# Decoder layer on one core: experts from parts, late query and key pieces moved into the attention slots, whole-array matmuls in rows

## The chip, the cores and the metric

The kernel runs on 1 core of a Trainium2 chip. The number is device time in microseconds (us) of one execution, from the median of several. PE is TensorE (PEld its weight loads), DVE VectorE, ACT ScalarE, POOL GpSimd, SP the engine that here only issues DMAs. PSUM has 8 banks of 512 f32 columns.

## The reference, cut to what matters

One decoder layer on 2048 rows of 256, all in f32: single-head attention, 16-head cross attention over 1601 rows of context, then a block of 16-head self attention and a mixture of 8 experts.

```python
x = x + attn(layernorm(x))                       # one head, 256 wide
x = x + xattn(layernorm(x), ctx)                 # 16 heads of 16, 1601 keys
# the last block
q, k, v = x @ Wq + bq, x @ Wk + bk, x @ Wv + bv  # 16 heads of 16, 2048 keys
ctx = softmax(q @ k.T / 4) @ v
x = x + layernorm(ctx @ Wo + bo, g1, be1)
gate_probs = softmax(x @ Wg + bg)
top_vals, top_idx = top_k(gate_probs, 2)
all_out = einsum('bsd,edf->bsef', x, We) + bexp  # all 8 experts
moe_out = sum(top_vals[..., None] * picked)
x = x + layernorm(moe_out, g2, be2)
```

## The kernel before, in words

Everything lies on the 128 partitions: 2048 rows are 16 tiles of 128 or 4 chunks of 512. Four programs run one after the other, each in its own block: the one-head attention (until about 290 us), `heads_layer("c", ...)` for the cross attention (to 967), `heads_layer("s", ...)` for the self attention (to 1769), and the expert stage.

**A heads layer.** The heads go in 4 groups of 4. Before the groups comes a prologue, whose order of work is the list `plan`: row transposes (`T`, in layer s also `C`), projections of queries and keys (`Q`, `K`), values (`V`), output products of the layer before (`O`), and "units". A `Q` or `K` piece `(what, n, m)` makes chunk n for heads 8m to 8m+7. PE multiplies, ACT adds the bias into `F`, DVE cuts off the low bits (`top`, line 930), POOL takes the rest (`rest`, line 798), and SP stores both parts to DRAM (`store`) and loads them back (`load_k`, `load_q`) in the layout of the attention: 3 x 16 rows of parts for each head, so that one 48-row float32r matmul gives an f32 score. Pieces with m = 0 serve groups 0 and 1, pieces with m = 1 (the list `second`) groups 2 and 3.

A **unit** (line 1048) is a 48-row matmul of 128 queries against a quarter of the keys, whose only use is its maximum: DVE reduces it (line 873). 64 units give the maxima of one chunk of queries for 4 heads. They use three PSUM banks in turn, so PE runs at most three units ahead of DVE. The prologue has 84 of them, a "turn" among them (a transpose of the maxima, from which `minus_max` on SP writes rows into `Q`).

After the prologue a group has 52 **slots** in layer c and 64 in layer s (a slot is 128 keys by 512 queries): 4 score matmuls (line 1140), exponentials on ACT (line 1010), products with the values (line 1162, matmuls of 32 columns), and 4 or 5 units of a later chunk. All of these use a part of PE's rows or columns. Whole-array matmuls (line 1122, `whole`, 128x128 by 128x512, f32, the result not used) are put into the last units of the prologue, `WARM` = 4 of them.

An f32 matmul of the program is two MATMUL records in the trace, a float32r one is one record.

**The expert stage.** After the output products and a layernorm, DVE makes a gate of 4 tiles (a chain of small operations, lines 1366 to 1390), PE makes for each tile of 128 rows and pair of experts a product of 512 columns (line 1536, an "M" item: two f32 matmuls), and DVE adds the two weighted halves up (line 1404, 8 a tile). At each fourth tile stand a transpose of the gate weights (line 1525) and two items with the expert bias (line 1530), whose copy by ACT (line 1489) the sums of the next tiles begin with. The order is the list `units` of this stage.

## Time and profile before

| | us |
|---|---|
| median of 3 runs | 1970.9 |
| lowest, highest | 1936.38, 2009.2 |
| the profiled execution, its own time | 1942.76 |
| its span, first to last instruction | 1940.9 |
| mean granted PE clock in it | 0.951 of full |

The page gives busy shares of the span: PE 96%, PEld 48%, DVE 75%, ACT 57%, POOL 11%. Matmul records overlap, so PE's busy share is no measure of how near the engine is to its peak. A granted clock of 1.00 is the full clock of 2.4 GHz, 0.50 the lower level of 1.2 GHz.

### The profile page before, as it was taken

The numbers are of one execution on the slowest core, as the hardware profiler recorded it, in microseconds if no ns is written. First come the engines' busy times: TensorE is split into PE (matmuls) and PEld (weight loads), VectorE is DVE, ScalarE is ACT, GpSimd is POOL, SyncE is SP. The second block draws the span as 40 slices with busy tenths as digits, with TensorE's granted clock in tenths as the row PEclk, the third lists the DMA queues.
The fourth block names the chain that finished last, engine by engine and source line by source line (L and its number), as shares of the span: only waits on it lengthen the run. The fifth ranks groups of instructions, "written<-read, shape, count | busy, mean of one in ns | idle before, by whom it ended". The sixth has DMA issues, their size and how long they took to land. (4 is left out here: it accounts for less than half of the span.)

```text
span 1940.9 us, 33056 instructions
## 1 busy us (share of the span) xinstructions
PE 1861.6 (96%) x13716; PEld 923.3 (48%) x13716; DVE 1454.4 (75%) x2778; ACT 1096.9 (57%) x1238; POOL 219.2 (11%) x408
## 2 busy tenths in 40 slices
PE   7999999899999999999889899999999999999898
PEld 4888884344444444444354233333333333335343
DVE  4333335567999999999256599999999999943777
ACT  3122222145777777777822178878778888885111
POOL 3011102500000000000022300000000000001511
PEclk9999999757999999999989599999999999999899
DMA  4000003402012012110014330113023011001000
GB/s 151 1 1 1 1 0 108 130 1 37 16 35 43 21 25 44 22 24 2 1 54 124 94 42 10 26 26 47 13 42 42 10 26 26 1 2 44 1 17 28
DMA packets 38725, 65.01 MB, mean 33 GB/s; under 512 B 9192, under 2 KB 18672, under 8 KB 37872
## 3 DMA queue, kind: packets, MB, share of 16 engines
q1 hardware_dynamic: 38576, 62.90, 15.1%
q8 instruction: 108, 1.77, 0.4%
q14 instruction: 41, 0.34, 0.1%
HBM read 44.39 MB, written 17.96 MB: 32 GB/s over the span
## 5 line engine op out<-in xcount | busy, mean ns | idle before, releaser
L873 DVE TENSOR_REDUCE arena_h<-PS 128x1 f32<-128x402 f32 (+1 forms) x2048 | 1160.8, 627 | 129.3 <-PE PS L1048 119.3
L1010 ACT ACTIVATE arena_h<-PS 128x1024 f32<-128x1024 f32 (+1 forms) x928 | 926.9, 1024 | 302.4 <-PE PS L1140 302.2
L1162 PE MATMUL PS<-arena_h 128*32 128x256 f32 (+1 forms) x7424 | 605.1, 400 | 9.1 <-ACT arena_h L965 6.1
L1140 PE MATMUL PS<-Q,KA 50*128 50x512 f32 (+1 forms) x1856 | 553.8, 452 | 3.3 <-ACT arena_h L1010 2.7
L1048 PE MATMUL PS<-KB,Q 48*128 48x402 f32 (+1 forms) x1024 | 355.0, 459 | 27.6 <-DVE arena_h L873 18.5
L1048 PE MATMUL PS<-KA,Q 48*128 48x402 f32 (+1 forms) x1024 | 344.7, 433 | 0.0
L1140 PEld LDWEIGHTS PS<-Q,KA 50*128 50x128 f32 (+1 forms) x1856 | 244.0, 188 | 142.6 <-issue 124.0
L1162 PEld LDWEIGHTS PS<-arena_h 128*32 128x32 f32 (+1 forms) x7424 | 149.9, 109 | 293.4 <-issue 200.2
L1048 PEld LDWEIGHTS PS<-KB,Q 48*128 48x128 f32 x1024 | 159.2, 197 | 202.1 <-DVE arena_h L873 137.5
L1048 PEld LDWEIGHTS PS<-KA,Q 48*128 48x128 f32 x1024 | 155.2, 188 | 148.2 <-DVE arena_h L873 98.7
L821 POOL TENSOR_TENSOR arena_h<-arena_h,cuts 128x16 f32<-128x16 f32 x32 | 7.1, 223 | 1057.7 <-DVE arena_h L877 1057.7
L1536 PE MATMUL PS<-arena_f 128*128 128x512 f32 x256 | 114.8, 602 | 0.0
L454 PE MATMUL PS<-arena_a 128*128 128x256 f32 x512 | 113.1, 379 | 0.0
L431 PE MATMUL PS<-kP,qs 128*128 128x512 f32 x384 | 103.9, 407 | 0.3 <-ACT kP L364 0.3
L454 PEld LDWEIGHTS PS<-arena_a 128*128 128x128 f32 x512 | 97.1, 190 | 13.7
L1404 DVE SCALAR_TENSOR_TENSOR arena_f<-PS,arena_f 128x256 f32<-128x256 f32 x128 | 61.8, 483 | 27.0 <-ACT arena_f L1489 20.2
L375 ACT ACTIVATE arena_a<-PS,nbias 128x2048 f32<-128x2048 f32 x16 | 31.5, 1969 | 82.6 <-DVE nbias L303 82.6
L381 ACT ACTIVATE arena_a<-PS 128x512 f32<-128x512 f32 x32 | 19.2, 599 | 98.9 <-PE PS L445 98.9
L1536 PEld LDWEIGHTS PS<-arena_f 128*128 128x128 f32 x256 | 48.0, 192 | 56.1 <-issue 54.5
L431 PEld LDWEIGHTS PS<-kP,qs 128*128 128x128 f32 x384 | 67.6, 189 | 12.8 <-issue 1.1
L883 DVE RECIPROCAL arena_h<-PS 128x16 f32<-128x16 f32 x32 | 8.1, 253 | 84.6 <-PE PS L1061 84.6
L987 ACT ACTIVATE arena_h<-PS,bcol 128x512 f32<-128x512 f32 (+1 forms) x32 | 21.3, 665 | 88.1 <-PE PS L1090 55.7
(148 smaller groups left out, 1063.0 us busy)
## 6 DMA issues: line engine op xcount, KB each, us to landing
Q<-c_q_parts SPq DMA_DIRECT2D x96, 64.0 KB, 2.5
Q<-s_q_parts SPq DMA_DIRECT2D x96, 64.0 KB, 2.9
KA<-s_k_parts SPq DMA_DIRECT2D x48, 128.0 KB, 4.7
KB<-s_k_parts SPq DMA_DIRECT2D x18, 256.0 KB, 9.0
c_q_parts<-arena_h SPq DMA_DIRECT2D x8, 512.0 KB, 2.8
s_k_parts<-arena_h SPq DMA_DIRECT2D x8, 512.0 KB, 3.1
s_q_parts<-arena_h SPq DMA_DIRECT2D x8, 512.0 KB, 2.9
KB<-c_k_parts SPq DMA_DIRECT2D x18, 200.1 KB, 6.4
```

Source lines behind the costliest of these rows:

```text
L375: act.activation(P1[:, :], S, ACT.Exp, bias=nbias[:, par:par + 1], scale=D ** -0.5, accum_out=rs[:, par:par + 1]).then_inc(exp_s, 1)
L381: act.activation(PT[:, par, 4 * j:4 * j + 4, :], PS[:, 4 + j % 2, :].rearrange("p (a b) -> p a b", a=4), ACT.Copy).then_inc(pta_s, 1)
L431: mm = pe.matmul(PS[:, n, :], qs[:, par, of_q, c, :].bitcast(F32R), kP[:, of_k, c, n * CH:(n + 1) * CH].bitcast(F32R), start=((of_q, of_k, ...
L454: mm = pe.matmul(PS[:, 6 + par, 0:D], PT[:, par, k, :], V1[:, k, :], start=(k == 0), stop=(k == NT - 1))
L873: dve.tensor_reduce(mxs[:, slot, row, k:k + 1], bank[:, 0:quarter], AX.X, ALU.max).then_inc(md_s, 1)
L987: act.activation(F[:, j % 2, 0:size], bank_of(e)[:, 0:size], ACT.Identity, bias=bcol[:, col:col + 1]).then_inc(act_s, 1)
L1010: act.activation(PX[0:rows, i % 2, 2 * pair:2 * pair + 2, :], PS[0:rows, 2 * pair:2 * pair + 2, :], ACT.Exp, scale=DH ** -0.5).then_inc(ex ...
L1048: pe.matmul(bank[:, 0:quarter], Q[at:at + ROWS, q % NCH, pair, tile * P:(tile + 1) * P].bitcast(F32R), source[at:at + ROWS, pair, lo:lo + ...
L1140: mm = pe.matmul(PS[0:rows, 2 * pair + half, :], KA[r, pair, kt * P:kt * P + rows].bitcast(F32R), Q[r, c, pair, :].bitcast(F32R), start=Tr ...
L1162: mm = pe.matmul(PS[32 * h:32 * h + 32, 6, at], VG[0:rows, kt, h, :], PX[0:rows, i % 2, 2 * (h % NPAIR) + h // NPAIR, at], start=(kt == 0 ...
L1404: ins = dve.scalar_tensor_tensor(MO[:, t, :], PS[:, u % 8, k * D:(k + 1) * D], small["wt"][:, t, 2 * e + k:2 * e + k + 1], MO[:, t, :], AL ...
L1536: mm = pe.matmul(bank, YT[:, c, i * P:(i + 1) * P], We[:, c, 2 * m:2 * m + 2, :].rearrange("p e f -> p (e f)"), start=(c == 0), stop=(c == ...
```

## The change

1. The `second` pieces leave the prologue. One of them is put at the end of slots 3, 9, 15, ... 45 of group 0, as an entry of the ring of three banks that the units use; DVE's and POOL's part follows four ring entries later.
2. The parts are kept in DRAM by head, `[H, 2, DH, N]`. A load is 4 DMAs where it was 6, a store 2 where it was 1 (the upper part goes as soon as DVE has it).
3. The whole-array matmuls: 4 in a row (`FILL`) before the first unit of the prologue, 6 in a row (`WARM`) after its last unit.
4. Experts by three float32r products of parts (top x top, top x rest, rest x top) instead of one f32 product. The weights are loaded and split in the last group of layer s: DVE (`experts_top`, after the last units), then POOL. The inputs are split in the expert stage, 512 columns at a time: DVE makes the upper part (`input_top`), ACT copies it, POOL makes the rest (`input_rest`).
5. The addition of the bias row `RBE2` to `xres` moves from the expert stage to POOL's work at the start of layer s.

```diff
-WARM = 4
+WARM = 6
+FILL = 4
...
-LOADS = 2 * len(K_PARTS)
+LOADS = 4
...
+            burst = lambda n, first: [("whole", first + i, 0) for i in range(n)]
             if cross:
                 plan = rows_of("T", 0) + [("Q", 0, 0)] + [("K", n, 0) for n in range(NCH)] + v_late[:3]
+                plan += burst(FILL, 0)
...
-                late += second
                 plan += weave(unit[:UNITS], late)
             else:
...
+                plan += burst(FILL, 0)
                 plan += weave(unit[:16], rows_of("T", 2) + [("K", 2, 0)] + rows_of("T", 3) + [("K", 3, 0)])
-                plan += weave(unit[16:UNITS], [("Q", n, 0) for n in range(1, NCH)] + v_late + second)
-            plan += unit[UNITS:UNITS + 8] + [("turn", 0, 0)]
-            plan += weave(unit[UNITS + 8:], [("whole", i, 0) for i in range(WARM)])
+                plan += weave(unit[16:UNITS], [("Q", n, 0) for n in range(1, NCH)] + v_late)
+            plan += unit[UNITS:UNITS + 8] + [("turn", 0, 0)] + unit[UNITS + 8:] + burst(WARM, FILL)
...
+            PIECE_AT, PIECE_EVERY, LATER = 3, 6, 4
+            piece_slots = {PIECE_AT + PIECE_EVERY * k: k for k in range(len(second))}
...
+                for half in range(2):
+                    at = half * HALF
+                    for to_rows, parts in ((rows_in(to, at, 2), slice(0, 2)),
+                                           (rows_in(to, at + 2 * DH, 1), slice(0, 1))):
+                        sp.dma_start(to_rows[:, :, lo:hi],
+                                     heads_of(kscr, parts, g, half)[:, :, lo:hi]).then_inc(loaded, 16)
...
+                        for part in range(2):
+                            sp.wait_ge(p3_s if part else p2_s, j + 1)
+                            sp.dma_start(scr[m * H // 2:(m + 1) * H // 2, part, :, at:at + size],
+                                         PRT[:, j % NPRT, part, 0:size]).then_inc(st_s[j % NPRT], 16)
...
+                    if not cross:
+                        for t in range(NT):
+                            pool.tensor_tensor(xres[:, t, :], xres[:, t, :], brow[:, RBE2, :],
+                                               ALU.add).then_inc(xb_s, 1)
...
+                def input_rest(n):
+                    for m in range(DC):
+                        pool.wait_ge(fsem["ytop"], DC * n + m + 1)
+                        pool.tensor_tensor(YP[:, n % 2, 1, m].bitcast(F32R), YT[:, m, n * CH:(n + 1) * CH],
+                                           ytop[:, n, m], ALU.subtract).then_inc(fsem["yrest"], 1)
+
                 for g in range(NCH):
+                    if g == 2:
+                        input_rest(0)
                     pool.wait_ge(fsem["y"], g + 1)
                     pool.tensor_tensor(xres[:, r, :], xres[:, r, :], hA[:, r, :], ALU.add).then_inc(fsem["res"], 1)
-                    pool.tensor_tensor(xres[:, r, :], xres[:, r, :], brows4(RBE2), ALU.add).then_inc(fsem["res"], 1)
...
+                input_top(0)
                 gate(0)
...
-                        for c in range(DC):
-                            mm = pe.matmul(bank, YT[:, c, i * P:(i + 1) * P],
-                                           We[:, c, 2 * m:2 * m + 2, :].rearrange("p e f -> p (e f)"),
-                                           start=(c == 0), stop=(c == DC - 1))
+                        steps = [(of_y, of_w, c) for c in range(DC) for of_y, of_w in ((0, WeHi), (0, WeLo), (1, WeHi))]
+                        for k, (of_y, of_w, c) in enumerate(steps):
+                            mm = pe.matmul(bank, YP[:, i // 4 % 2, of_y, c, i % 4 * P:(i % 4 + 1) * P].bitcast(F32R),
+                                           of_w[:, c * NCH + m].bitcast(F32R),
+                                           start=(k == 0), stop=(k == len(steps) - 1))
```

What the change does to PE's order in the prologue of layer c, shown around its last third. Before (units are the rows at line 1048, key and query projections those at 1084 and 1090, a whole-array matmul 1122, the first score 1140):

```order
L1048 MATMUL PS<-KB,Q 128x402 x3
L1090 MATMUL PS<-hT,W 128x512 x2
L1048 MATMUL PS<-KB,Q 128x402 x11
L1055 MATMUL PS<-ident,arena_h 128x128
L1048 MATMUL PS<-KB,Q 128x402
L1122 MATMUL PS<-W,ident 128x512
L1048 MATMUL PS<-KB,Q 128x402 x3
L1122 MATMUL PS<-W,ident 128x512
```

And the same stretch now (units at 1146, projections 1191, values 1216, whole-array matmuls 1223, scores 1241):

```order
L1216 MATMUL PS<-Wkv,CTXO 128x256 x4
L1146 MATMUL PS<-KB,Q 128x402 x5
L1174 MATMUL PS<-ident,hA 128x128 x4
L1146 MATMUL PS<-KB,Q 128x402 x5
L1191 MATMUL PS<-hT,W 128x512 x2
L1146 MATMUL PS<-KB,Q 128x402 x12
L1153 MATMUL PS<-ident,arena_h 128x128
L1146 MATMUL PS<-KB,Q 128x402 x12
L1223 MATMUL PS<-W,ident 128x512 x6
L1241 MATMUL PS<-Q,KA 128x512 x3
```

Between two other items stand now 5 units where there were 3, the eight last projections are gone, and the whole-array matmuls have nothing between them. In layer s there are 4 or 5 units between items where there were 2 or 3.

PE in layer c, group 0, at the end of slot 3, where the first of the moved pieces (line 1185) now stands between the slot's last unit and the scores of slot 4:

```order
L1263 MATMUL PS<-arena_h 32x256 x4
L1146 MATMUL PS<-KB,Q 128x402
L1185 MATMUL PS<-CTXO,Wkv 128x512 x2
L1241 MATMUL PS<-Q,KA 128x512 x3
L1146 MATMUL PS<-KB,Q 128x402
```

POOL in the expert stage, after the four small chains of the first layernorm: the split of the first inputs (line 1421) stands behind two additions to `xres` (line 1430):

```order
L1411 TENSOR_TENSOR arena_h<-mv,rstd 128x4
L1413 TENSOR_SCALAR arena_h<-arena_h 128x4
L1430 TENSOR_TENSOR xres<-xres,hA 128x1024 x2
L1421 TENSOR_TENSOR KA<-hT,CTXO 128x512 x2
L1430 TENSOR_TENSOR xres<-xres,hA 128x1024 x2
```

Before, the same place had two additions for each of the four row groups and no split.

## Rows read from the trace of the kernel before

**Rows 1.** The page's slices: granted PE clock in 40 equal parts, 9 is full.
```profile
PEclk9999999757999999999989599999999999999899
```

**Rows 2.** Windows: length, busy us (instructions) by engine, PE clock, DMA share, GB/s.
```profile
386.80:460.00 73.20, 73.19 (x403) 31.55 (x399) 44.34 (x84) 33.13 (x36) 0.88 (x4) 0.50 0.16 23
460.00:533.20 73.20, 73.20 (x693) 35.00 (x685) 69.63 (x141) 53.81 (x59) 1.76 (x8) 1.00 0.05 13
1102.70:1116.00 13.30, 13.25 (x71) 5.09 (x67) 9.43 (x15) 7.03 (x7) 0.00 (x0) 0.51 0.01 1
```

**Rows 3.** PE timeline, prologue of layer c: start, length, instructions, idle before.
```profile
300.90 7.60 PE L1115 MATMUL PS<-Wkv,CTXO 128*128 128x256 f32 x24
309.52 0.42 PE L1048 MATMUL PS<-KB,Q 48*128 48x402 f32 x1 [1.01 <-DMA KB<-c_k_parts]
...
313.52 3.76 PE L1090 MATMUL PS<-hT,W 128*128 128x512 f32 x4
...
348.49 1.98 PE L1090 MATMUL PS<-hT,W 128*128 128x512 f32 x4
...
363.46 1.67 PE L1048 MATMUL PS<-KB,Q 48*128 48x402 f32 x3 [8.06 <-DVE arena_h L873]
...
375.33 2.08 PE L1122 MATMUL PS<-W,ident 128*128 128x512 f32 x2
...
386.75 1.05 PE L1140 MATMUL PS<-Q,KA 50*128 50x512 f32 x4
```

**Rows 4.** PE timeline, prologue of layer s.
```profile
1004.76 0.79 PE L1048 MATMUL PS<-KB,Q 48*128 48x512 f32 x1 [4.69 <-DMA Q<-s_q_parts]
...
1023.39 3.52 PE L1090 MATMUL PS<-hT,W 128*128 128x512 f32 x4
...
1077.95 1.39 PE L1048 MATMUL PS<-KB,Q 48*128 48x512 f32 x2 [8.71 <-DVE arena_h L873]
1079.27 3.78 PE L1090 MATMUL PS<-hT,W 128*128 128x512 f32 x4
1082.98 1.22 PE L1048 MATMUL PS<-KB,Q 48*128 48x512 f32 x3
...
1102.72 0.63 PE L1140 MATMUL PS<-Q,KA 50*128 50x512 f32 x2
```

**Rows 5.** DVE timeline in both prologues: reductions of units, and a `top`.
```profile
323.32 4.58 DVE L873 TENSOR_REDUCE arena_h<-PS 128x1 f32<-128x402 f32 x9 [1.19 <-PE PS L1048]
...
362.50 0.43 DVE L930 TENSOR_SCALAR arena_h<-arena_h 128x512 int32<-128x512 int32 x1 [10.07 <-DMA c_k_parts<-arena_h]
...
1086.22 4.27 DVE L873 TENSOR_REDUCE arena_h<-PS 128x1 f32<-128x512 f32 x7
```

**Rows 6.** POOL timeline, layer c: the same operation one group apart.
```profile
580.35 0.22 POOL L821 TENSOR_TENSOR arena_h<-arena_h,cuts 128x16 f32<-128x16 f32 x1 [21.24 <-DVE arena_h L877]
...
720.08 0.22 POOL L821 TENSOR_TENSOR arena_h<-arena_h,cuts 128x16 f32<-128x16 f32 x1 [21.23 <-DVE arena_h L877]
```

**Rows 7.** PE timeline: float32r products of the first stage, then expert stage.
```profile
45.37 5.73 PE L431 MATMUL PS<-kP,qs 128*128 128x512 f32 x24 [0.29 <-ACT kP L364]
...
1807.80 1.01 PE L1525 MATMUL PS<-ident,arena_f 128*8 128x128 f32 x4 [9.39 <-DVE arena_f L1390]
...
1830.49 12.26 PE L1536 MATMUL PS<-arena_f 128*128 128x512 f32 x28
1842.59 0.60 PE L1525 MATMUL PS<-ident,arena_f 128*8 128x128 f32 x4
...
1875.28 0.60 PE L1525 MATMUL PS<-ident,arena_f 128*8 128x128 f32 x4
```

**Rows 8.** Expert stage, DVE timeline: a gate step, the first sums of tile 8.
```profile
1798.02 2.00 DVE L1379 TENSOR_TENSOR arena_f<-arena_f 128x32 f32<-128x32 f32 x1
...
1879.42 4.12 DVE L1404 SCALAR_TENSOR_TENSOR arena_f<-PS,arena_f 128x256 f32<-128x256 f32 x8 [5.14 <-ACT arena_f L1489]
```

**Rows 9.** POOL: an addition to `xres` (timeline), and `rest` over the span (groups by line).
```profile
1797.59 2.37 POOL L1318 TENSOR_TENSOR xres<-xres,hA 128x1024 f32<-128x1024 f32 x1
...
L798 POOL TENSOR_TENSOR arena_h<-arena_h 128x512 f32<-128x512 f32 x30 | 38.1, 1273 | 120.9 <-DVE arena_h L930 120.9
```

More of the change, by code:

```diff
@@ L644, in heads_layer @@
                 elif what == "turn":
-                    sp_plan.append(("rows", 0, 0))
+                    sp_plan += [("load", len(split) - len(second) - 1, 0), ("rows", 0, 0)]
                 elif what in "KQ":
@@ L679, in slot_turned @@
                     entries.append(("out", outs[i]))
+                if first and i in piece_slots:
+                    entries.append(("piece", piece_slots[i]))
                 return entries
@@ L694, in heads_layer, with sync_of @@
             assert rings["first"][-3:] == rings["middle"][-3:]
+            first_dve, first_pool, waiting = [], [], []
+            for r, (what, n) in enumerate(rings["first"]):
+                if waiting and r >= waiting[0][0] + LATER:
+                    j = waiting.pop(0)[1]
+                    first_dve.append(("top", j, 0))
+                    first_pool.append(("rest", j, 0))
+                if what == "piece":
+                    waiting.append((r, len(split) - len(second) + n))
+                    continue
+                first_dve.append((what, n, r))
+                if what == "unit" and n % UNITS == UNITS - 1:
+                    first_pool.append(("minus", n // UNITS, 0))
+            assert not waiting
+            def sync_of(g):
+                todo = [(turn_slot(q), "rows", q) for q in range(1, 5)]
+                if g + 1 < NG:
+                    todo += [(turn_slot(1) + 1, "lower keys", 0), (3 * KT + aq[0][1], "upper keys", 0),
+                             (NCH * KT, "upper keys", 1)]
+                    todo += [((c + 1) * KT, "queries", c) for c in range(NCH)]
+                if g == NG - 1 and not cross:
+                    todo += [(2 * KT, "experts", 0)]
+                if g == 0:
+                    todo += [(i + 2, "store", len(split) - len(second) + k) for i, k in piece_slots.items()]
+                return sorted(todo)
             def ring_bank(kind, r):
@@ L712, in bank_free, with copies @@
                     pe.wait_ge(mc_s, chunks + n + 1)
+                elif what == "piece":
+                    pe.wait_ge(act_s, sum(1 for e in prep if e[0] != "O") + n + 1)
                 else:
                     pe.wait_ge(un_s, chunks + n + 1)
+            def copies(n):
+                return sum((min(hi, keys // P) > lo) + (hi > keys // P) for lo, hi in aq[:n])
             with nc.Block() as block:
@@ L889, in entry, with experts_top @@
                                               ALU.mult).then_inc(un_s, 1)
+                    def experts_top():
+                        dve.wait_ge(we_in, 32)
+                        for n in range(NE):
+                            dve.tensor_scalar(WeT[:, n].bitcast(I32), WeR[:, n].bitcast(I32), TOP, None,
+                                              ALU.bitwise_and).then_inc(we_top, 1)
                     def group(g, kind):
                         for r, (what, n) in enumerate(rings[kind]):
+                            if not cross and kind == "last" and (what, n) == ("out", NCH - 1):
+                                experts_top()
                             entry(kind, r, what, n, g * NCH * UNITS, g)
@@ L949, in _ @@
                             last_rows()
-                    group(0, "first")
+                    for what, n, r in first_dve:
+                        if what == "top":
+                            top(n)
+                        else:
+                            entry("first", r, what, n, 0, 0)
                     for g in range(1, NG - 1):
@@ L1017, in group @@
                                 sums(chunks + i // KT - 1)
+                            if kind == "first" and i in piece_slots:
+                                k = piece_slots[i]
+                                r = rings[kind].index(("piece", k))
+                                biased(second[k], PS[:, ring_bank(kind, r), :], len(prep) + k + 1)
                     group(0, "first")
@@ L1062, in entry, with piece @@
                             mm.then_inc(ut_s, 1)
+                    def piece(kind, r, n):
+                        bank_free(pe, kind, r, 0, 0)
+                        projection(second[n], PS[:, ring_bank(kind, r), :])
                     def transposes(e):
@@ L1184, in group @@
                             for what, n in turned:
[L1185 removed]
+                                if what == "piece":
+                                    piece(kind, r, n)
+                                else:
+                                    entry(kind, r, what, n, base, g)
                                 r += 1
```

192 lines of the change are left out of this document (112 added, 80 removed).

## The prediction

> **What bounds the kernel.** I read the page's slices first. PE has work in nearly every slice, so the question is at which clock. The row of granted clocks [rows 1] dips in three places: the start of layer c, the start of layer s (each of slices of 48.5 us), and a little at the start of the expert stage. I then cut those places into windows. In the first 73.2 us of layer c's slots PE is busy without a gap and its clock is 0.50: 403 matmul records. The next 73.2 us, the same kind of slots at 1.00, hold 693 [rows 2]. So the same work takes 1.72 times as long at the low clock, and nothing in the instructions of those slots ends it; it ended at 460. In layer s the low stretch of slots is 13.3 us [rows 2].
>
> The timelines say what the engine did before. In both prologues PE stands idle for more than 8 us: 8.06 and 8.71 [rows 3, 4]. The release came from DVE, which itself waited 10.07 us for a store of parts [rows 5], so that the stores and loads of the second pieces behind one another on SP's queue are the cause. After the idle time a dense pair of f32 matmuls takes 3.6 to 3.8 us instead of 1.98 [rows 3, 4], and with four whole-array matmuls put singly between units the clock was still low at the first score.
>
> In full-clock slots PE is the bound (73.20 of 73.20 busy, DVE 69.63 [rows 2]). In the expert stage it is PE too: from one transpose of gate weights to the next it takes 32.7 us, the sixteen M items at 12.1/7 = 1.73 us being 27.7 of it [rows 7]; DVE waits 5.14 us in each such block [rows 8].
>
> **The sum**, against the profiled execution's own 1942.8 us (its span is 1940.9). That execution is near the fastest of the three; the median, 1970.9, is 28 us above it. The stretches of low clock are the only part of this profile without a fixed cause for its end, and I take the spread to be theirs. I make no term of those 28 us.
>
> *Layer c, prologue.* The first unit is at 309.5 after 1.0 us of waiting, the dense matmuls end at 308.5. Four whole-array matmuls take 4 x 0.99 us (a 128x512 f32 product is 1.98/2 at the full clock, 2.08 at the low one [rows 3]), so the first unit comes at 312.5. Then 64 units with 13 items among them (6 transposes, 3 queries, 4 values), 5 units to an item. DVE needs 4.58/9 = 0.51 us for a unit [rows 5]. A transpose item hides behind DVE: 5 x 0.51 = 2.5 us each, 15 in all. A dense item of 1.9 (query) to 2.4 us (values, 8 records at 7.60/24) leaves DVE with three filled banks, and about 1.6 us pass until PE is through the next five units: 3.5 to 3.9 us each, 25 in all (the last value item is half). End of the 64 units: 352.5. Between dense items the array now sees less work than before (1.9 of 3.5 us, it was 1.9 of 2.5), and the transposes bring 5 us with none. At 313.52, after such a stretch, a query item took 3.76 instead of 1.98; I allow this for all three: +5. The 20 units of the tail are DVE's, 10 us: 368. The six whole-array matmuls in a row: 6.0 us at the full clock, 12.5 at the low one. The tail before them is units alone, so they start low; dense stretches of 3.5 to 4 us raised the clock at 313.5 and at 1023.4, and a little more gives 8.4. First score at 376.5, it was 386.75 [rows 3]: **-10**. The stall of 8.06 us goes with the pieces; late next is nothing on SP, whose queue then holds the last first-half query load and four small row copies.
>
> *Layer s, prologue.* The four whole-array matmuls fit into the 4.69 us wait for the queries [rows 4], so they are free; without that wait they would cost 4. Until 1023.4 the work is the same; two DMAs less a load, -1. Then 48 units with 11 items of 1.9 us. DVE needs 4.27/7 = 0.61 a unit; with 4.4 units between, an item and its units take 1.9 + 1.4 = 3.3: 36.5 us, end at 1059. Low-clock allowance again +5. Tail 20 x 0.61 = 12.2, row of six 8.4: first score at 1084.5, it was 1102.7 [rows 4]: **-18**. The stall of 8.71 us and eight items with their units are in this.
>
> *The pieces in the slots.* PE is the bound there, so each piece costs its 1.98 us [rows 3]: in layer c seven and one of 65 columns, **+14.7**; in layer s eight, **+15.8**. The bounds are 0 (if PE has slack after all) and 3.8 (at the low clock). ACT's bias copy, DVE's `top` of 0.43 [rows 5] and POOL's 1.27 [rows 9] lie beside PE's work: DVE has 3.6 us free in 73 and stands during the piece itself. If that cover were gone, 8 x 0.43 = 3.4 us a layer. Behind SP's waits for the first piece's two stores, in slot 5, stand row copies that are due some seven slots later. The added `RBE2` rows keep POOL busy about 9.5 us (4096 columns at 2.37 for 1024 [rows 9]) at the beginning of layer s; the first rest may come some 2 us late, and nobody waits for it.
>
> *The clock in the slots.* I expect six whole-array matmuls in a row to raise the clock, and the slots to keep it: from 460 to the end of layer c and from 1116 to the end of layer s they kept it with the same instructions [rows 1]. Layer c: 73.2 x (1 - 403/693) = **-30.6**. Layer s: 13.3 x 0.42 = **-5.6**.
>
> The Trainium skill (TensorE: Matmul & The Clock Gate, section "Why this matters for your kernels") says that it is enough to keep TensorE busy without pauses to have the full clock. The trace disagrees, since 73 us of PE without a gap stayed at 0.50. By that rule the row of six would change nothing in the slots, and the sum would lack its clock terms (the second case below).
>
> *Experts.* An M item becomes six float32r matmuls. 24 of them in a row take 5.56 us to the next instruction [rows 7], 0.232 each: 1.39 for 1.73, 0.34 x 64 = 22 us less on PE. A block of four tiles goes from 32.7 to 27.3 on PE. DVE has at most 27.6 of work in a block (32.7 less the 5.14 it waits) and gets two tops of 0.43, so up to 28.4. DVE becomes the bound; I take 28, and three blocks gain 4.7 each: -14. The start is later: the M items of tile 0 wait for POOL's rests, which stand behind two additions of 2.37 and take 1.27 each [rows 9]: 1797.6 + 7.3 = 1804.9, where three items had been done in the shadow of the gate. The gate itself ends some 2 us sooner, because its steps of 2.00 us [rows 8] end with POOL's additions and these are fewer. Three items at a low clock after 12 us of idling, then the transposes: +2. Together **-12** (bounds 0 and -20). Splitting the weights lies in the last 50 us of layer s, where DVE has no units left, and POOL's last two rests end well before 1805: 0.
>
> Sum: -10 - 18 + 14.7 + 15.8 - 30.6 - 5.6 - 12 = -46, that is **1897**.
>
> **Other ways it could go.**
> - *A, the rows do not set the clock.* It stays low in the first slots as in this profile, or falls again after a few of them: +36, **1933**. For it: why the slots stayed low for 73 us and then rose is not in the trace. Against: the clock was up again behind the dense items at 313.5 and 1023.4, and each piece in the slots is another such item.
> - *B, the thinned-out prologues run at the low clock throughout.* Every dense item takes 1.9 us more: 7 in layer c (14) and 11 in layer s (21), less the 10 allowed: +25, **1922**. For it: 369 to 386, when units dominate, is low. Against: three units between items kept it.
> - *C, the experts gain nothing*, because DVE's chain of sums and the wait for the bias copies last as long as before: +12, **1909**.
> - *D, slower than before.* The slots keep the low clock through the whole first group. A group of layer c is 139.7 us [rows 6] at the full clock, and 0.72 x 139.7 = +101: **1998**; with layer s as well (64 slots at layer c's 2.69 us are 172, +124) **2122**. The place is the first score after the six matmuls; it decides if they leave the clock low and the eight pieces fail too. A dense pair at 1079.27 did leave it low: the three units of 512 columns behind it took 1.22 [rows 4], 0.41 each, and 512 columns at 1.2 GHz are 0.43. Against: six in a row are three times as long.
>
> **Chances.** Forecast 0.56, A 0.19, B 0.10, C 0.08, D 0.07. A measurement of this kernel tells 2% from no change: 1931.5 and 2010.3 are the marks. Faster: 0.56 + 0.10 + 0.08 and 0.07 of A, 0.81. Slower: both layers low, 0.04. Within 2%: 0.15. The range: downwards no low-clock allowance (-10), rows that rise at once (-5), experts at -20 (-8), some of the pieces hidden (-6): 1868. Upwards A with a few us of B: 1940. That leaves out D, the upper part of A and a little below, less than 2 in 10.
>
> **What would show it.** Granted clock 1.00 from the first slots of both layers; first score near 376 and, counted from the start of layer s, 18 us sooner; chunks with pieces about 2 us longer for each piece they hold; no wait over 5 us on PE in the prologues; M items at 1.39 us with DVE's wait for the bias copy under 1 us and blocks under 29 us. I am wrong if the slots after the rows of six are at 0.50, if the prologue's query items take 3.8 us, or if a piece costs a slot far more than 2 us.

## The result, and the profile after

| | median of all executions | fastest to slowest | profiled execution (span) |
|---|---|---|---|
| before | 1966.2 us (20) | 1935.0 to 2133.4 | 1942.8 (1940.9) |
| changed | **1944.8 us** (20) | 1907.5 to 1956.1 | 1910.6 (1908.8) |

The ratio of the two is **0.990, interval 0.985 to 0.994**: about 1% faster, which counts as no change at 2%. The forecast was 1897 in a range of 1868 to 1940, so it missed by 48 us and the range by 5. (The ratio leaves out executions more than 1.5% above the fastest of their kernel, so the long tail of the kernel before is in its median and not in the ratio.) The median of the kernel before is 1966.2 here, where the prediction had 1970.9 from three executions.

Two things are seen in the executions of the changed kernel. The tail from 1991 up, which nine of the twenty of the kernel before are in, is gone. And the profiled execution is one of the two fastest of twenty: six lie at 1927 to 1934 and twelve at 1945 to 1956. The page, of one of these two (in this and all later blocks, lines between those shown are left out):

```profile
span 1908.8 us, 33331 instructions
PE 1825.6 (96%) x13868; PEld 946.1 (50%) x13868; DVE 1460.2 (76%) x2794; ACT 1099.9 (58%) x1246; POOL 246.8 (13%) x444
PEclk9999999699999999999999899999999999999899
```

Against [rows 1] the dip in the two slices behind layer c's first score is gone, and one slice of each prologue is left. By stages, from the same marks in both traces (first score and first transpose of layer s on PE, last reciprocal of the attention on DVE, end of the span), in us:

| stretch | before | changed | difference | forecast |
|---|---|---|---|---|
| start to first score, layer c | 386.75 | 380.52 | -6.2 | -10 |
| layer c's slots, to the start of layer s | 581.6 | 568.3 | -13.3 | -15.9 |
| start of layer s to its first score | 134.4 | 117.0 | -17.3 | -18 |
| layer s's slots, to the last reciprocal | 666.5 | 681.0 | +14.5 | +10.2 |
| from there to the end | 171.7 | 161.9 | -9.8 | -12 |
| sum | 1940.9 | 1908.8 | -32.1 | -45.7 |

The timeline of PE in layer c's prologue (start, length, instructions) answers to [rows 3]:

```profile
309.67 3.70 PE L1223 MATMUL PS<-W,ident 128*128 128x512 f32 x8
336.98 3.31 PE L1191 MATMUL PS<-hT,W 128*128 128x512 f32 x4
357.50 3.29 PE L1191 MATMUL PS<-hT,W 128*128 128x512 f32 x4
373.19 7.41 PE L1223 MATMUL PS<-W,ident 128*128 128x512 f32 x12
380.52 0.74 PE L1241 MATMUL PS<-Q,KA 50*128 50x512 f32 x4
```

The row of six is the fourth line. The two query items ahead of it take 3.3 us instead of 1.98: the thinned prologue fell to the low clock, and the row found it low. No wait above 0.52 us is left among the units, where there was one of 8.06. In layer s (it answers to [rows 4]) two DMA waits are left, of 1.82 and 3.97 us, and the stall of 8.71 is gone; the last line is a moved piece at 1.98 us:

```profile
984.59 0.50 PE L1146 MATMUL PS<-KB,Q 48*128 48x512 f32 x1 [1.82 <-DMA Q<-s_q_parts]
1000.63 0.79 PE L1146 MATMUL PS<-KB,Q 48*128 48x512 f32 x1 [3.97 <-DMA KB<-s_k_parts]
1057.84 8.11 PE L1223 MATMUL PS<-W,ident 128*128 128x512 f32 x12
1075.70 1.98 PE L1191 MATMUL PS<-hT,W 128*128 128x512 f32 x4
```

So in this execution the change does what it was forecast to do, 14 us short. What this profile cannot say is why that execution is rare. The mean granted clocks of the others point at the answer: 0.975 and 0.977 in the two fastest, 0.959 to 0.964 in the six at 1927 to 1934, 0.948 to 0.955 in the twelve at 1945 to 1956.

### The profile page after: what moved, and what is told of

Its sections match the earlier page's. It is cut to its first block and busy times, and to the rows that moved or that the text cites. A ratio compares the mean times of both kernels' runs of the same rounds, so it can differ in the third digit from the quotient of the medians.

```text
span 1908.8 us, 33331 instructions
## 1 busy us (share of the span) xinstructions
PE 1825.6 (96%) x13868; PEld 946.1 (50%) x13868; DVE 1460.2 (76%) x2794; ACT 1099.9 (58%) x1246; POOL 246.8 (13%) x444
## 5 line engine op out<-in xcount | busy, mean ns | idle before, releaser
L1263 PE MATMUL PS<-arena_h 128*32 128x256 f32 (+1 forms) x7424 | 589.3, 391 | 9.2 <-ACT arena_h L1059 6.3
L1241 PE MATMUL PS<-Q,KA 50*128 50x512 f32 (+1 forms) x1856 | 541.4, 443 | 3.2 <-ACT arena_h L1104 2.9
L1241 PEld LDWEIGHTS PS<-Q,KA 50*128 50x128 f32 (+1 forms) x1856 | 237.1, 183 | 152.1 <-issue 133.6
L1666 PE MATMUL PS<-KB,KA 128*128 128x512 f32 x256 | 87.3, 410 | 16.7 <-POOL KA L1421 16.6
L860 POOL TENSOR_TENSOR arena_h<-arena_h 128x512 f32<-128x512 f32 (+1 forms) x32 | 38.9, 1217 | 308.6 <-DVE arena_h L1020 308.6
L1523 DVE SCALAR_TENSOR_TENSOR arena_h<-PS,arena_h 128x256 f32<-128x256 f32 x128 | 61.8, 483 | 12.5 <-ACT arena_h L1614 8.5
L310 DVE COPY arena_a<-PS 128x512 f32<-128x512 f32 x32 | 22.1, 691 | 59.9 <-PE PS L446 59.9
```

The costliest lines, as they stand in the source:

```text
L310: dve.tensor_copy(PT[:, par, 4 * j:4 * j + 4, :], PS[:, 4 + j % 2, :].rearrange("p (a b) -> p a b", a=4)).then_inc(ptd_s, 1)
L860: pool.tensor_tensor(PRT[:, j % NPRT, 1, 0:size], F[:, j % 2, 0:size], PRT[:, j % NPRT, 0, 0:size], ALU.subtract).then_inc(p3_s, 1)
L1241: mm = pe.matmul(PS[0:rows, 2 * pair + half, :], KA[r, pair, kt * P:kt * P + rows].bitcast(F32R), Q[r, c, pair, :].bitcast(F32R), start=Tr ...
L1263: mm = pe.matmul(PS[32 * h:32 * h + 32, 6, at], VG[0:rows, kt, h, :], PX[0:rows, i % 2, 2 * (h % NPAIR) + h // NPAIR, at], start=(kt == 0 ...
L1523: ins = dve.scalar_tensor_tensor(MO[:, t, :], PS[:, u % 8, k * D:(k + 1) * D], small["wt"][:, t, 2 * e + k:2 * e + k + 1], MO[:, t, :], AL ...
L1666: mm = pe.matmul(bank, YP[:, i // 4 % 2, of_y, c, i % 4 * P:(i % 4 + 1) * P].bitcast(F32R), of_w[:, c * NCH + m].bitcast(F32R), start=(k = ...
```

## Experiments

The kernels of one group ran on one chip, each group on another, beside 23, 31 and 12 executions of the kernel before: medians 1965.2, 1965.3 and 1947.9, all between 1929 and 2167. All experiments start from the changed kernel unless another is named.

### First group: is it the clock, and whose doing is it?

**same_again.** The changed kernel once more, to profile another of its executions.

> The changed kernel once more, for the spread of its executions and one more profile. Theory 1 (the typical execution loses time in the thinned-out prologues): times again in groups near 1908, 1930 and 1950; in a profile that is not of the fastest group the dense items of a prologue (query or value items) take 3.6 to 3.9 us instead of 1.98, and the slots are at the full clock. Theory 2 (the typical execution loses it in the first slots): the windows after the row of six show a clock of 0.50 for 20 us or more.

Median 1946.7 (1920.6 to 1956.4, 12 executions). This profile is a typical one, span 1950.1. PE's timeline from the row of six on (the line at 401.91 is the first moved piece):

```profile
379.07 8.04 PE L1223 MATMUL PS<-W,ident 128*128 128x512 f32 x12
390.19 0.64 PE L1263 MATMUL PS<-arena_h 128*32 128x256 f32 x8
391.33 1.08 PE L1263 MATMUL PS<-arena_h 128*32 128x256 f32 x8
401.91 3.22 PE L1185 MATMUL PS<-CTXO,Wkv 128*128 128x512 f32 x3
463.93 1.12 PE L1159 MATMUL PS<-ident,arena_h 128*128 128x128 f32 x4
464.84 2.38 PE L1185 MATMUL PS<-CTXO,Wkv 128*128 128x512 f32 x3
```

The same eight matmuls take 0.64 and then 1.08. The windows of 2 us tell when (length, busy us and instructions of PE, PEld, DVE, ACT and POOL, **granted clock**, DMA share, GB/s):

```profile
386.00:388.00 2.00, 2.00 (x10) 0.86 (x8) 0.00 (x0) 0.41 (x1) 0.00 (x0) 1.00 0.00 0
388.00:390.00 2.00, 1.25 (x8) 0.60 (x7) 2.00 (x4) 2.00 (x3) 0.00 (x0) 1.00 0.00 0
390.00:392.00 2.00, 2.00 (x22) 0.70 (x18) 1.74 (x5) 1.36 (x2) 0.00 (x0) 0.81 0.00 0
392.00:394.00 2.00, 2.00 (x11) 1.26 (x7) 0.96 (x3) 0.48 (x1) 0.00 (x0) 0.50 0.04 8
```

The row did raise the clock. It fell again some 4 us behind the row, in the first two slots, after two microseconds in which PE was busy for 1.25 only; then it stayed at 0.50, with PE busy without a gap, until transposes and a piece came one behind the other at 464. Two pieces before that, at 401.91 and 432.73, had not raised it. One_product, below, has the same slots, and its profile the same stretch (0.50 from 391 to 466), so the fall is in two profiles. What decides between such an execution and the fast one is not shown: the fast one has the same thin slots and nearly the same two waits (0.49 and 0.26 us, here 0.48 and 0.27) and kept the clock. The same stretch as one window, first of this execution, then of the one shown with the result:

```profile
392.00:466.00 74.00, 74.00 (x369) 30.74 (x365) 39.65 (x76) 29.16 (x32) 3.42 (x6) 0.50 0.17 37
```

```profile
392.00:466.00 74.00, 74.00 (x642) 34.87 (x646) 63.31 (x129) 52.01 (x59) 5.95 (x12) 1.00 0.23 51
```

From layer c's first score to layer s this execution needs 599.2 us, the other 568.3: **30.9 us**, which is the -30.6 of the forecast's clock term, not gained. The other stretches are within 8 us of that one's (layer c's prologue 6.5 longer, expert stage 161.8).

**no_rows.** The added rows taken out; four whole-array matmuls singly between units, as before.

```
-FILL = 4
+FILL = 0
-            plan += ... + unit[UNITS + 8:] + burst(WARM, FILL)
+            plan += weave(unit[UNITS + 8:], [("whole", i, 0) for i in range(4)])
```

> The changed kernel with the whole-array matmuls as before: none ahead of the first unit, four put singly into the last units. Theory 1: the rows cost 4 + 2 us and decide the clock of the first slots; without them layer c's first slots are at 0.50 until a moved piece or chance ends it, so 15 to 40 us slower than the changed kernel, with a longer tail of times (2000 and more). Theory 2 (the rows do nothing, the moved pieces raise the clock): the same time as the changed kernel within 5 us.

Median 1938.0 (1933.9 to 1962.0, 12 executions), 9 us better than with the rows in the same group, but never as fast as the 1907 to 1921 that the kernel with rows reaches at times. The ratios to the kernel before, 0.998 (0.992 to 1.003) without the rows and 0.993 (0.987 to 1.000) with them, do not tell the two apart. So the 15 to 40 us more and the tail that theory 1 expected did not come. The slots start at 0.50, and the clock rises at the end of the first moved piece, 3.22 us at 406.76 (timeline, then windows); in same_again a piece of the same length did not do it:

```profile
406.76 3.22 PE L1186 MATMUL PS<-CTXO,Wkv 128*128 128x512 f32 x3
```

```profile
400.00:405.00 5.00, 5.00 (x31) 2.22 (x27) 2.70 (x5) 2.25 (x3) 0.00 (x0) 0.50 0.01 3
410.00:415.00 5.00, 5.00 (x40) 2.10 (x38) 3.48 (x8) 3.76 (x5) 1.27 (x1) 0.91 0.03 6
```

**before_rows.** The kernel before with the rows of four and six, nothing else.

```
-WARM = 4
+WARM = 6
+FILL = 4
+                plan += [("whole", i, 0) for i in range(FILL)]     # both layers
-            plan += weave(unit[UNITS + 8:], [("whole", i, 0) for i in range(WARM)])
+            plan += unit[UNITS + 8:] + [("whole", FILL + i, 0) for i in range(WARM)]
```

> The kernel before with only the whole-array matmuls of the change: four in a row ahead of the first unit, six in a row after the last. Theory 1: the long low-clock stretch of layer c's first slots (31 us in its profile) goes and the tail of times above 2000 with it, so its profile is near 1910 + 10 and its median 25 us or more under the kernel before. Theory 2: the same as the kernel before, a few us slower in its fast executions for the six extra products (about 6 us).

Median 1934.2 (1908.7 to 1986.4, 6 executions), ratio 0.988 (0.979 to 0.997): the rows alone are worth at least as much as the whole change, and are as unreliable. In the profiled execution the clock fell within 6 us of the first score (389.33) and came back at 440, though this kernel has no piece in its slots. The last whole-array work before that was a transpose of 0.48 us at 435.93:

```profile
390.00:395.00 5.00, 4.24 (x30) 1.33 (x26) 3.93 (x8) 3.65 (x4) 0.00 (x0) 0.76 0.01 3
430.00:440.00 10.00, 10.00 (x59) 3.96 (x54) 5.75 (x11) 4.14 (x5) 0.00 (x0) 0.50 0.01 3
440.00:450.00 10.00, 10.00 (x99) 4.57 (x91) 9.19 (x19) 7.48 (x9) 0.00 (x0) 0.98 0.97 130
```

**pieces_back.** The second pieces back in the prologues, rows kept.

```
+                late += second
-                plan += weave(unit[16:UNITS], [("Q", n, 0) for n in range(1, NCH)] + v_late)
+                plan += weave(unit[16:UNITS], [("Q", n, 0) for n in range(1, NCH)] + v_late + second)
-            piece_slots = {PIECE_AT + PIECE_EVERY * k: k for k in range(len(second))}
+            piece_slots = {}
```

> The changed kernel with the second pieces back in the prologue, everything else as changed (rows, layout, experts by parts). My sum gives the move -10 - 18 + 6 (allowances and rows apart) against + 14.7 + 15.8, so near nothing or some us slower than the changed kernel: 0 to +8 in the fastest executions. If the thinned-out prologues are what the typical execution loses (theory 1), this kernel, whose prologues are denser, has a median equal to or below the changed kernel's (1945). Theory 2: it has the spread of the kernel before, since no dense piece stands in its slots.

Six executions: 1884.5, 1909.7, 1932.5, 1932.9, 1966.2, 2156.8. The best is 23 us below the changed kernel's best, and the tail is back. The profiled one (span 1964.4) is the mechanism of rival D for one layer, though not its full price: the clock fell at about 389 and stayed at 0.50 to 577, most of layer c's first group, without a gap on PE. Layer c's slots take 630.2 us, 74 more than dense_back's below; rival D had 101.

```profile
390.00:576.00 186.00, 186.00 (x1027) 78.82 (x1027) 109.58 (x209) 81.01 (x87) 2.65 (x12) 0.50 0.07 14
580.00:590.00 10.00, 10.00 (x104) 4.84 (x100) 9.86 (x20) 7.55 (x9) 0.00 (x0) 1.00 0.26 61
```

It came back some 3 us behind a row of transposes (1.12 us at 573.25), as in the kernel before at 460 (1.12 us at 456.87); two such rows before it, at 453.58 and 513.41, had not done it.

The new theory: the slots mostly keep whichever clock they have once they are under way, the thin first two slots lose it in most executions, and something denser gives it back at times, which no profile here lets one foresee. The moved pieces are such a thing, and a dear one.

### Second group: hold the clock through the first two slots

**dense_slots.** A whole-array matmul ahead of every other unit in slots 0 and 1 of each layer's first group, into the unit's own bank, which the unit then overwrites: five matmuls in layer c and four in layer s (the expectations say six; the profiles show five and four, 1.12 us each).

```
+DENSE = 2
+                            if dense:     # ahead of the unit's matmul, after bank_free
+                                pe.matmul(bank, ident[:, :], W[:, 0, :, :].rearrange("p c d -> p (c d)"),
+                                          start=True, stop=True)
-                                    entry(kind, r, *units[n], base, g)
+                                    entry(kind, r, *units[n], base, g, kind == "first" and i < DENSE and n % 2 == 0)
```

> The changed kernel, and in the first two slots of each layer's first group a whole-array matmul of 128x512 (about 1.2 us at the full clock) ahead of every other query item of the unit matmuls, six per layer, behind the row of six that is already there. Theory A (the slots' own work cannot hold the clock across the thin first two slots, and whole-array work there would): the granted clock stays at 1.00 from the row on in the profiled execution, the full clock costs 2 times 6 times 1.2 = 15 us, the 40 us of low clock in the c layer's first slots go, and the median falls from 1945 to about 1920, with fewer executions over 1944. Theory B (the fall is a matter of chance once the row is over, whatever slots 0 and 1 hold): the clock falls a few us later, behind the added matmuls, and the median rises to about 1960. Theory C (the low stretch costs the slots little since ACT or DVE bind them): plus 15 us with the clock full, 1960.

Median **1930.1, all twelve between 1921.9 and 1936.7**, ratio 0.993 (0.989 to 0.997). The spread of 49 us is 15 us. Theory A had the mechanism right and its median 10 us too low. In the profiled execution every window from the row on is full, where same_again fell:

```profile
385.00:390.00 5.00, 5.00 (x16) 1.84 (x14) 0.21 (x1) 1.18 (x2) 0.11 (x1) 1.00 0.00 0
390.00:395.00 5.00, 5.00 (x22) 1.75 (x22) 2.97 (x6) 2.92 (x3) 0.00 (x0) 1.00 0.00 0
395.00:400.00 5.00, 5.00 (x41) 2.19 (x42) 3.41 (x7) 1.94 (x2) 0.00 (x0) 1.00 0.01 3
```

**moved_row.** As dense_slots, without the row of six ahead of the first score.

```
-WARM = 6
+WARM = 0
```

> As dense_slots, but the row of six ahead of the first score is taken out, so the same number of whole-array matmuls as in the changed kernel stand spread over the first two slots. Theory A: spread over 20 us of slots they are too thin to raise the clock where it is low, and the low stretch lasts to the first pieces, around 1945 to 1955. Rival: what counts is only that the low stretch is ended once the slots run; then the clock is full from slot 1 or 2 on, at no cost over the changed kernel, and the median falls to about 1915 to 1925.

Median 1930.8 (1924.4 to 1936.2). The rival was right about layer c, and 6 us too low in time: the spread matmuls raise the clock themselves (0.50 in the first two windows below; the fifth of them, at 396.62, takes 1.69 us where the others took 2.07, and the clock is full behind it), so a row ahead of the slots is not needed where something dense stands in them. In layer s the four such matmuls (1074.65 to 1087.9) did not raise it: the clock stayed at 0.50 to 1104, behind the first moved piece, so this is not certain either.

```profile
385.00:390.00 5.00, 5.00 (x12) 1.82 (x9) 2.12 (x4) 2.05 (x2) 0.00 (x0) 0.50 0.00 0
390.00:395.00 5.00, 5.00 (x17) 1.23 (x15) 1.06 (x2) 1.02 (x1) 0.00 (x0) 0.50 0.00 0
395.00:400.00 5.00, 5.00 (x30) 2.00 (x29) 2.33 (x5) 1.03 (x2) 0.00 (x0) 0.72 0.00 0
```

```profile
396.62 1.69 PE L1148 MATMUL PS<-W,ident 128*128 128x512 f32 x2
```

**dense_back.** dense_slots with the edit of pieces_back.

> The second pieces back in the prologues, the row of six kept, and the same six whole-array matmuls per layer in the first two slots. Second pieces in the slots cost about 23 us in the fastest executions (1884.5 against 1907.5). Theory A: the clock is held at 1.00 through the first two slots and then by the slots themselves, median about 1885 to 1900, no execution over 1960. Theory B: without pieces in the slots nothing ends a low stretch, and a low stretch of up to 185 us (as with the pieces back alone) comes again in some executions: median 1935 to 1950 with a tail over 1960.

Median **1892.4, all six between 1890.8 and 1895.0**, ratio 0.974 (0.968 to 0.979): faster than both kernels, and with a spread of 4 us. So the moved pieces cost 37.7 us in the median once the clock is held, 30.2 in the two profiled executions; the other 7.5 are not placed. By stages (dense_slots less dense_back): layer c's prologue 387.6 - 382.0 = **+5.6**, its slots 572.4 - 556.0 = +16.4 (2.05 a piece), layer s's prologue 117.2 - 129.6 = -12.4, its slots 685.3 - 665.9 = +19.4 (2.42 a piece), the expert stage +1.3. Layer c's prologue is *shorter* with eight more items in it. By all profiles the gap is about 3 us in the mean: the first score with the row of six ahead of it and no pieces in the prologue comes at 380.5 (the result's), 386.8, 387.0 and 387.6, with them at 381.0, 382.0 and 384.7. The last first-half query item of each, and the last second-half piece, which only dense_back has there (dense_slots first):

```profile
363.25 3.78 PE L1195 MATMUL PS<-hT,W 128*128 128x512 f32 x4
```

```profile
338.36 1.98 PE L1196 MATMUL PS<-hT,W 128*128 128x512 f32 x4
360.23 1.98 PE L1196 MATMUL PS<-hT,W 128*128 128x512 f32 x4
358.89 1.41 PE L1151 MATMUL PS<-KB,Q 48*128 48x402 f32 x3 [1.09 <-DVE arena_h L953]
```

The second pieces filled time in which PE waited for DVE anyway, and the clock was at 1.00 with them until 365. Without them it is low from 323 on, but for two stretches of 3 us. And with them in place the stall of 8.06 us [rows 3] is 1.09: it was not the pieces' doing.

**one_product.** The experts' two products with a remainder left out of the computation; a third of the records stays.

```
-... for of_y, of_w in ((0, WeHi), (0, WeLo), (1, WeHi))]
+... for of_y, of_w in ((0, WeHi),)]
```

> The changed kernel with the experts' matmuls cut to the product of top parts by top parts (the two products with a remainder are left out), a third of the records. If PE still bounds the expert stage (161.9 us from the slots' last reciprocal to the end in the changed kernel), the period of a round of four tiles falls from 29.1 us to well under 27, and the stage by 8 to 25 us. If VectorE's sums and mixing already bound it, period and stage stay within 2 us, and the fp32r products gained what there was to be gained.

Median 1940.3 (1911.9 to 1948.3, 8 executions), inside the changed kernel's range. From the last reciprocal to the end 156.8 us, where same_again has 161.8: two thirds of the expert matmuls gone, and 5 us. The same window of both, in which the stage began at the same time (1788.2 and 1788.3), one_product first:

```profile
1860.00:1900.00 40.00, 30.30 (x108) 19.05 (x108) 36.37 (x94) 8.48 (x16) 11.18 (x26) 0.71 0.06 20
```

```profile
1860.00:1900.00 40.00, 38.88 (x183) 30.75 (x182) 34.79 (x90) 8.98 (x17) 11.28 (x26) 1.00 0.04 15
```

The clock is lower for it, and PE stands idle a quarter of the time, mostly for POOL's remainders (us in total, times, longest), the first of which come no sooner (1819.93 against 1820.07):

```profile
PE PS L1666 <- POOL KA L1421: 27.1, 4, 12.0
```

Where the 5 us lie is seen from DVE's reciprocals in the gates (start of each; the last two, one_product first):

```profile
1876.96 0.18 DVE L1492 RECIPROCAL arena_h<-arena_h 128x4 f32<-128x4 f32 x1
1906.06 0.18 DVE L1492 RECIPROCAL arena_h<-arena_h 128x4 f32<-128x4 f32 x1
```

```profile
1882.15 0.18 DVE L1492 RECIPROCAL arena_h<-arena_h 128x4 f32<-128x4 f32 x1
1911.28 0.18 DVE L1492 RECIPROCAL arena_h<-arena_h 128x4 f32<-128x4 f32 x1
```

From the first gate to the second one_product needs 33.8 us where same_again needs 37.0, then 28.3 for 30.1; from the third on nothing is gained, 29.1 in both to the fourth and 38.8 in both to the end. There DVE's longest wait is 0.5 us in either. So in the later half of the stage DVE sets the pace, as the forecast had it, and in the earlier half PE and the wait for the remainders have a part.

### Third group: what the parts are worth at a clock that holds

**before_dense.** The kernel before with the rows and the six matmuls of dense_slots (both edits above).

> The kernel before with the two rows of whole-array matmuls (four, and six ahead of the first score) and the six whole-array matmuls of the first two slots in each layer, and nothing else of the change: pieces in the prologue, experts in single products. Against dense_back it lacks the experts' part alone. If the experts' part is worth what its stage shows in the profiles (171.6 and 170.0 us with single products, 159 to 162 with products of parts), the median is 10 us above dense_back's 1892, about 1902, and as narrow (within 10 us), since the spread of the kernel before, 1931 to 2106, is only the low clock of its slots. If the spread comes from something else, or the weights' split ahead of the experts costs the slots what the stage gains, the median is within 4 us of 1892, or spread over 50 us and more.

Median 1915.6 (1914.3 to 1920.2), ratio 0.988 (0.983 to 0.993). The kernel before, otherwise spread over 1929 to 2167 on this chip, is down to 6 us: its spread was the low clock of its first slots. Against dense_back it is 23 us slower, not 10 (on another chip; 19.8 in the two profiles); I had left out that it lacks the changed transfers too. By stages: expert stage 169.9 to 159.3, -10.6, as expected; layer c's prologue 390.2 to 382.0, -8.1; layer s's 130.8 to 129.6; the slots of both layers within 0.2. The stalls are still there with the old transfers, and not in dense_back:

```profile
365.00 1.67 PE L1054 MATMUL PS<-KB,Q 48*128 48x402 f32 x3 [6.79 <-DVE arena_h L876]
1050.45 1.39 PE L1054 MATMUL PS<-KB,Q 48*128 48x512 f32 x2 [8.92 <-DVE arena_h L876]
```

```profile
1047.05 1.29 PE L1151 MATMUL PS<-KB,Q 48*128 48x512 f32 x2 [1.00 <-DVE arena_h L953]
```

**back_moved_row.** dense_back with `WARM = 0`.

> As dense_back, without the row of six ahead of the first score: six whole-array matmuls per layer in the first two slots only. If matmuls spread over the first slots raise a low clock by themselves, as in moved_row (full from 397), the slots are full from the second on; the row's 2 times 7.4 us go, some 6 us of low clock in the first slots come back per layer, and the median lies at 1885 to 1895. If the row is needed, without pieces in the slots a low stretch of 60 to 190 us comes in some executions: over 1930.

Median 1899.5: two executions at 1889.5 and 1890, four at 1898 to 1902, so the median is 5 us above the range that was expected. Ratio 0.978 (0.973 to 0.983). The profile is of the fastest; in it the first score comes at 376.5, 5.6 sooner, and the clock is full from 390. The four others have a mean granted clock of 0.967 to 0.971 where it has 0.975, that is some 15 to 30 us more at 0.50 in each, far from the 60 to 190 us that were feared. Where, no profile shows. So the best execution without the row is as good as those with it, and the times are less even.

**rest_first.** dense_back, and POOL makes the first two remainders ahead of its residual additions.

```
-                    if g == 2:
+                    if g == 0:
                         input_rest(0)
```

> As dense_back, and GpSimd subtracts the first round's remainders of the experts' input (2.48 us for two) ahead of its first two residual additions (4.64 us) instead of behind them. In dense_back PE sat idle for 12.03 us ahead of the first expert product, until the second remainder. If this wait is on the path, the first product starts 4.6 us sooner and the median falls by 3 to 5 us, to 1888. If VectorE's gate work (its small steps of 2.2 us each beside the additions) and its sums are what the stage hangs on, nothing: 1892.

Median **1888.4** (1886.1 to 1893.3), ratio 0.973 (0.969 to 0.978), the lowest median here. Dense_back's 1892.4 is of another chip, so what the edit itself is worth is read from the profiles: the first expert product waits 7.43 us instead of 12.03, and the stage goes from 159.3 to 156.6, so 2.7 of the 4.6 us reach its end:

```profile
1767.87 0.76 PE L1671 MATMUL PS<-KB,KA 128*128 128x512 f32 x1 [12.03 <-POOL KA L1426]
```

```profile
1761.73 0.76 PE L1671 MATMUL PS<-KB,KA 128*128 128x512 f32 x1 [7.43 <-POOL KA L1426]
```

## Why the prediction was wrong, point by point

- **The step that failed**: "I expect six whole-array matmuls in a row to raise the clock, and the slots to keep it", -30.6 in layer c. The first half holds in every profile. The second is rival A's "or falls again after a few of them", which I gave 0.19 and which typical executions do: 30.9 us lost again in same_again, and the same stretch of 75 us at 0.50 in one_product. The reason given, that the slots had kept the clock from 460 and 1116 on [rows 1], was drawn from full slots, while the place in question is slots 0 and 1: slot 0 has no products, and PE waits there for the first exponentials. dense_slots fills just these, its profile keeps the clock, and none of its twelve executions is over 1937. That the thinness of these slots is the reason is argued from this and not shown by itself, and why the fast executions get through them stays open. Rival A's arithmetic, from the best executions, gave 1933; the median is 12 above that.
- **"I make no term of those 28 us."** I said that the stretches of low clock were the likely cause of the spread and then forecast the time of an execution without any. before_dense shows that they are the cause: 6 us of spread. The sum was made for the best execution (1897, measured 1907.5 to 1910.6) and offered as the median. These two terms are the miss; most others below came out near their size.
- **The pieces in the slots**, +14.7 and +15.8, were mis-sized by little: 16.4 and 19.4 (dense_slots against dense_back). In layer s 0.4 us a piece more than its own 1.98; what these are I did not separate.
- **Layer c's prologue**, -10, measured -6.2. "The stall of 8.06 us goes with the pieces" was the wrong cause: before_dense keeps stalls of 6.79 and 8.92 with the pieces in place and the old transfers, dense_back has the pieces and 1.09. What took it away is in the transfers: each part is stored as soon as it is there, by a DMA of its own, and a load has four DMAs for six; I did not part the two. The pieces' removal by itself made this prologue 5.6 us longer (dense_slots against dense_back), by rival B's mechanism: query items at 3.4 to 3.8 us, low clock from 323. I had allowed 5 us for it and not seen that the pieces had been free there. The -6.2 is of the rare execution: same_again, with the same prologue, has +0.3.
- **Layer s's prologue**, -18, measured -17.3: right in size, in part by luck. Of it the pieces are 12.4. The stall of 8.71 us, which was in the sum, is worth less than its length: from before_dense to dense_back it goes from 8.92 to 1.00 with the pieces in place, and the prologue from 130.8 to 129.6. In same_again the same prologue measured -13.2.
- **Experts**, -12, measured -9.8 (10.6 at a steady clock). A block of four tiles takes 29.1 us (forecast 28, before 32.7 [rows 7]), seen on the first sums of two blocks in the changed kernel's DVE timeline:

```profile
1846.48 4.12 DVE L1523 SCALAR_TENSOR_TENSOR arena_h<-PS,arena_h 128x256 f32<-128x256 f32 x8
1875.60 4.11 DVE L1523 SCALAR_TENSOR_TENSOR arena_h<-PS,arena_h 128x256 f32<-128x256 f32 x8
```

  That DVE becomes the bound holds for the later half of the stage (one_product: 29.1 and 38.8 us with or without two thirds of PE's matmuls); it was 1 us a block slower than I took it. The later start was in the sum, and could be had back in part: rest_first.
- **The rule weighed**, of the Trainium skill (TensorE: Matmul & The Clock Gate, section "Why this matters for your kernels"), that TensorE kept busy without pauses has the full clock: the runs speak against it again, with over 180 us of gapless slots at 0.50 in pieces_back. The same section's advice against longer pauses of PE between bursts does not account for the fall at 391 either: the waits ahead of it were 0.48 and 0.27 us. (The prediction called this "the second case below"; without the clock terms its sum is rival A's, the first.)

In all, of the medians: a clock that holds is worth 50 us to the kernel before (1966 to 1916; 32 beside its own group's 1947.9), transfers and experts 23, moving the pieces costs 38, and the change has the rows but does not hold the clock, 15 more (1944.8 against dense_slots' 1930.1). That is where the 46 us went: -50 - 23 + 38 + 15 = -20. The steps come from different groups of executions, so the first is good to some 18 us and the others to a few.

## What to carry to other kernels

A profile shows one execution. When the runs spread by more than the change is worth, find the stretch that differs between executions before you cost anything, and price the median, not the best one. Work that fills the waits of a thin stage may be free, and may be what holds the clock there: look what the stage runs at without it before moving it to a stage where the same engine is the bound. Where a stage can lose the clock at its thin beginning and wins it back only by chance, put dense work into that beginning, and not only ahead of it.

## What the hardware showed

- The same instructions run stably at either clock: in layer c's first group PE was busy without a gap at 1.00 (the result's profile) or at 0.50 for over 180 us (pieces_back). Long runs of the slots' matmuls (48 to 50 rows, or 32 columns in use) went by without a rise. What stood ahead of a rise differs: one piece from 406.8 to 410.8 (no_rows), five whole-array matmuls spread over 16 us (moved_row, 397), a row of transposes of 1.12 us some 4 us before (the kernel before, 460; pieces_back, 577), one transpose of 0.48 us (before_rows, 440). And the same kinds of work went by without one: two pieces in same_again, four spread matmuls in moved_row's layer s. So none of them is a rule.
- VectorE's small steps on two tensors slow down beside GpSimd's additions of two tensors; a reduction of one tensor in the same place keeps its 0.19 us (first line below). The gate's `TENSOR_TENSOR` of 128x32 takes 0.19 us alone and 2.20 beside the two additions in dense_back (4.64 us for both); in rest_first the third and fourth such step have 2.07 and 2.30, since the additions stand later. The Trainium skill (SBUF — State Buffer, section "Terms") says that the two engines share a pair of ports and that the loser waits for the other's whole instruction; the trace agrees, 2.2 being one addition's length. The steps in dense_back:

```profile
1760.62 0.19 DVE L1499 TENSOR_REDUCE arena_h<-arena_h 128x4 f32<-128x32 f32 x1
1760.84 2.20 DVE L1500 TENSOR_TENSOR arena_h<-arena_h 128x32 f32<-128x32 f32 x1
1763.08 2.26 DVE L1501 TENSOR_TENSOR arena_h<-arena_h 128x32 f32<-128x32 f32 x1
```
